# Four-head attention units written out with the next unit's first scores last, and the bands' convolution beside the top-k projection

### Which function is being tuned?

```python
# L1: 4 heads of 32 channels over n = 4096 pixels
scores = jnp.einsum('bhdn,bhdm->bhnm', q, k) * scale
attn = jax.nn.softmax(scores, axis=-1)
out = jnp.einsum('bhnm,bhdm->bhdn', attn, v)

# L2: four quarters of the image, one low band and three high bands of 32 x 32
ll = (x1 + x2 + x3 + x4) * 0.5
lh = (-x1 - x2 + x3 + x4) * 0.5
hl = (-x1 + x2 - x3 + x4) * 0.5
hh = (x1 - x2 - x3 + x4) * 0.5
high = jnp.concatenate([lh, hl, hh], axis=1)
ll_out = _sparse_attn(ll, ...)      # top-k attention, its projection, a group norm
high_out = _high_enhance(high, ...) # 3x3 depthwise convolution, group norm, silu, 1x1, group norm
x_rec = _iwt(ll + ll_out, high_out[:, :C], high_out[:, C:2 * C], high_out[:, 2 * C:])
```

### What was edited?

In a unit of L1 that has both `ua` and `ub`, the first scores of `ua` are issued after the last sums of `ub`; the loop over pairs of units on TensorE becomes straight code. In L2 two stages become one: the totals go to other PSUM banks, ScalarE scales the image at the stage's start, GpSimd writes the zeros, VectorE makes the bands after the first inverse, and TensorE runs the convolution in four pieces around the projection and the group norm's sums; VectorE's nine taps are split around the norm.

```diff
--- before.py
+++ after.py
@@ -251,6 +251,7 @@
         gn_stats, gn_sums, gn_var, gn_sd, gn_ready = events("gn_stats", "gn_sums", "gn_var", "gn_sd", "gn_ready")
         o2_taken, o2_divided, o2_made, ao_done = events("o2_taken", "o2_divided", "o2_made", "ao_done")
         dw2_made, pw2_made, ho_made = events("dw2_made", "pw2_made", "ho_made")
+        pad_zeroed, pad_made, folded = events("pad_zeroed", "pad_made", "folded")
         u1_made, u1_copied, u2_ready, u2_made, u2_copied, u3_ready = events(
             "u1_made", "u1_copied", "u2_ready", "u2_made", "u2_copied", "u3_ready")
         (xp_made,) = events("xp_made")
@@ -276,7 +277,7 @@
         LOWEST, RANGE = -0.25 - 2.0 ** -12, 0.5 + 2.0 ** -11
 
         block = ctx.enter_context(nc.Block())
-        STAGES = 18
+        STAGES = 17
 
         def stage_end(eng, b, at):
 
@@ -431,6 +432,11 @@
                             a_tile(t, a_col).then_inc(L.tile_scored, 1)
                             t += 1
 
+                def first_scores():
+                    pe.wait_ge(L.tile_free, ua * TILES + (TILES + 2))
+                    pe.wait_ge(L.p_ready, ua * STEPS + 1)
+                    a_scores(0, a_col).then_inc(L.scored, 1)
+
                 for s in range(STEPS):
                     planned = (PAIR_PLAN if L is L0 else TILE_PLAN)[s] if ua is not None else 0
                     tiles(min(planned, 1))
@@ -443,10 +449,8 @@
                                     last = mm(PS[at:at + 2, i, r * BLK:(r + 1) * BLK], NHL[:, 4 * i + r, :], k("ident"),
                                               start=True, stop=True)
                                 last.then_inc(L.tile_scored, 1)
-                        if s == STEPS - 1:
-                            pe.wait_ge(L.tile_free, ua * TILES + (TILES + 2))
-                            pe.wait_ge(L.p_ready, ua * STEPS + 1)
-                            a_scores(0, a_col).then_inc(L.scored, 1)
+                        if s == STEPS - 1 and (L is L0 or ub is None):
+                            first_scores()
                     if ub is not None and s + 1 < STEPS:
                         pe.wait_ge(L.p_ready, ub * STEPS + (s + 2))
                         b_scores(s + 1, b_col).then_inc(L.scored, 1)
@@ -454,6 +458,8 @@
                     if ub is not None:
                         b_sums(ub, s)
                     tiles(max(planned - 2, 0))
+                if L is L1 and ua is not None and ub is not None:
+                    first_scores()
 
             pe_at = [0]
             with pe.Fori(0, nb) as b:
@@ -540,7 +546,7 @@
                     return dict(b_scores=l1_scores(p), b_sums=l1_sums(p))
 
                 unit(L1, 96, ua=u1, a_col=0, **a1(0))
-                with pe.Fori(0, NCH - 1) as q:
+                for q in range(NCH - 1):
                     unit(L1, 96, ua=u1 + q * 2 + 1, a_col=q * CH, **a1(1), ub=u1 + q * 2, b_col=q * CH, **b1(0))
                     unit(L1, 96, ua=u1 + q * 2 + 2, a_col=q * CH + CH, **a1(0), ub=u1 + q * 2 + 1, b_col=q * CH, **b1(1))
                 unit(L1, 96, ua=u1 + (2 * NCH - 1), a_col=N - CH, **a1(1), ub=u1 + (2 * NCH - 2), b_col=N - CH, **b1(0))
@@ -677,25 +683,29 @@
                     last.then_inc(gn_sums, 1)
 
                 for j in range(4):
-                    mm(PS[:, j, :], k("zsel"), O2[:, j // 2, chunk(j % 2)], start=True, stop=True).then_inc(z2_spread, 1)
+                    mm(PS[:, 4 + j, :], k("zsel"), O2[:, j // 2, chunk(j % 2)], start=True, stop=True).then_inc(z2_spread, 1)
+
+                def convolve(g, t):
+                    pe.wait_ge(pad_made, b * 3 + (g + 1))
+                    for tap in range(9):
+                        src = PAD[g].rearrange("p (y x) -> p y x", x=S2 + 2)[:, 16 * t + tap // 3:16 * t + tap // 3 + 16,
+                                                                          tap % 3:tap % 3 + S2]
+                        last = mm(PS[:, 2 * g + t, :].rearrange("p (y x) -> p y x", x=S2),
+                                  DG[:, (9 * g + tap) * 128:(9 * g + tap + 1) * 128], src,
+                                  start=(tap == 0), stop=(tap == 8))
+                    last.then_inc(dw2_made, 1)
+
+                convolve(0, 0)
+                convolve(0, 1)
                 pe.wait_ge(o2_divided, b + 1)
                 for t in range(2):
                     for g in range(2):
                         last = mm(PS[:, 4 + t, :], w("proj2")[:, g * C:(g + 1) * C], O2[:, g, chunk(t)],
                                   start=(g == 0), stop=(g == 1))
                     last.then_inc(o2_made, 1)
+                convolve(1, 0)
                 group_sums(0, 1, "g4")
-                stage_end(pe, b, pe_at)
-
-                for g in range(2):
-                    for t in range(2):
-                        for tap in range(9):
-                            src = PAD[g].rearrange("p (y x) -> p y x", x=S2 + 2)[:, 16 * t + tap // 3:16 * t + tap // 3 + 16,
-                                                                              tap % 3:tap % 3 + S2]
-                            last = mm(PS[:, 2 * g + t, :].rearrange("p (y x) -> p y x", x=S2),
-                                      DG[:, (9 * g + tap) * 128:(9 * g + tap + 1) * 128], src,
-                                      start=(tap == 0), stop=(tap == 8))
-                        last.then_inc(dw2_made, 1)
+                convolve(1, 1)
                 group_sums(1, 3, "g12")
                 stage_end(pe, b, pe_at)
                 for o in range(3):
@@ -977,12 +987,11 @@
                     act.wait_ge(gn_var, b * 5 + (g + 1))
                     go(SDG[:, 0:tiles], VAR[:, 0:tiles], ACT.Sqrt, bias=EPS6).then_inc(gn_sd, 1)
 
+                go(XHB, X[:, :], ACT.Copy, scale=0.5).then_inc(xh2_made, 1)
                 group_sd(0, 1)
                 act.wait_ge(gn_ready, b * 5 + 1)
                 go(AO.rearrange("p (t n) -> p t n", t=2), PS[:, 4:6, :], ACT.Identity,
                    bias=SH(0)[:, 0:1], scale=SC(0)[:, 0:1]).then_inc(ao_done, 1)
-                go(XHB, X[:, :], ACT.Copy, scale=0.5).then_inc(xh2_made, 1)
-                stage_end(act, b, act_at)
                 group_sd(1, 3)
                 act.wait_ge(gn_ready, b * 5 + 2)
                 for g in range(3):
@@ -1081,6 +1090,9 @@
                             for i in range(2):
                                 nc.gpsimd.memset(KS2[m][i][96:98, :], 1.0)
                         pool.drain()
+                    if n == 13:
+                        for g in range(3):
+                            nc.gpsimd.memset(PAD[g], 0.0).then_inc(pad_zeroed, 1)
                     if n == STAGES - 1:
 
                         for g in range(NCH):
@@ -1523,36 +1535,31 @@
                 def stat(i, n):
                     return BST[:, i * 6 * n:(i + 1) * 6 * n].rearrange("p (c six) -> p c six", six=6)
 
-                for j in range(4):
+                def inverse(j):
                     dve.wait_ge(z2_spread, b * 4 + (j + 1))
-                    v.reciprocal(RC2[:, j // 2, chunk(j % 2)], PS[:, j, :])
-                dve.drain()
-                for g in range(2):
-                    tt(O2[:, g, :], O2[:, g, :], RC2[:, g, :], ALU.mult)
-                dve.drain().then_inc(o2_divided, 1)
-                for t in range(2):
-                    dve.wait_ge(o2_made, b * 2 + (t + 1))
-                    v.bn_stats(BST[:, 6 * t:6 * t + 6], PS[:, 4 + t, :])
-                dve.drain().then_inc(xin_free, 1)
-                group_norm(0, 1, lambda i: stat(i, 2), w("agn_g"), w("agn_b"))
-                dve.wait_ge(ao_done, b + 1)
-                tt(LL, LL, AO, ALU.add)
-                for g in range(3):
-                    v.memset(PAD[g], 0.0)
-                dve.drain()
+                    v.reciprocal(RC2[:, j // 2, chunk(j % 2)], PS[:, 4 + j, :])
+
+                inverse(0)
                 dve.wait_ge(xh2_made, b + 1)
                 q00, q10, q01, q11 = quarter(XHB, 0, 0), quarter(XHB, 1, 0), quarter(XHB, 0, 1), quarter(XHB, 1, 1)
                 tt(half(TMPB[0]), q00, q10, ALU.add)
                 tt(half(TMPB[1]), q01, q11, ALU.add)
                 tt(half(TMPB[2]), q10, q00, ALU.subtract)
-                tt(half(TMPB[3]), q11, q01, ALU.subtract)
+                tt(half(TMPB[3]), q11, q01, ALU.subtract).then_inc(folded, 1)
+                dve.wait_ge(pad_zeroed, b * 3 + 3)
+                dve.wait_ge(folded, b + 1)
+                dve.sem_inc(wait_passed, 1)
+                tt(inner(0), half(TMPB[1]), half(TMPB[0]), ALU.subtract).then_inc(pad_made, 1)
+                tt(inner(1), half(TMPB[2]), half(TMPB[3]), ALU.add).then_inc(pad_made, 1)
+                tt(inner(2), half(TMPB[3]), half(TMPB[2]), ALU.subtract).then_inc(pad_made, 1)
+                for j in range(1, 4):
+                    inverse(j)
                 dve.drain()
-                tt(inner(0), half(TMPB[1]), half(TMPB[0]), ALU.subtract)
-                tt(inner(1), half(TMPB[2]), half(TMPB[3]), ALU.add)
```

(21 more changed lines are left out.)

### What did one profiled run look like?

The page is one execution under the profiler, slowest core; times in us unless marked ns, Lnnn a source line. Parts: engine busy times, 40 slices in busy tenths (PEclk is TensorE's granted clock), DMA queues, the critical chain, the costliest instruction groups (busy, mean ns, idle before and its releaser), DMA issues.

```text
span 10660.1 us, 134800 instructions
## 1 busy us (share of the span) xinstructions
PE 7747.2 (73%) x34952; PEld 2278.7 (21%) x34952; DVE 6993.0 (66%) x12088; ACT 4952.5 (46%) x6300; POOL 3395.7 (32%) x1535
## 2 busy tenths in 40 slices
PE   8889995336888999533698899953369889995336
PEld 2222221003222222100322222210032222221003
DVE  5367775885536777588553677758855367775885
ACT  3334554762333555576233355557623335554762
POOL 5634451000463445100046344510004634441000
PEclk9989998668998999866899899976689989997667
DMA  0000000000000000000000000000000000000000
GB/s 23 4 22 1 1 1 1 0 1 8 9 3 22 1 1 1 1 0 1 8 9 6 19 1 1 1 0 0 1 8 9 8 17 1 1 1 0 0 1 8
DMA packets 20509, 54.25 MB, mean 5 GB/s; under 512 B 6304, under 2 KB 6304, under 8 KB 18592
## 3 DMA queue, kind: packets, MB, share of 16 engines
q1 hardware_dynamic: 10656, 33.21, 1.0%
q10 hardware_dynamic: 9216, 12.60, 0.5%
HBM read 12.23 MB, written 8.39 MB: 2 GB/s over the span
## 4 chain that ended last, share of the span: by engine, by line
PE 55%; DVE 18%; issue 15%; ACT 5%; POOL 3%; DVEq 3%; ACTq 2%; DMA 0%; POOLq 0%; SPq 0%; PEldq 0%
PE PS L358 18%; PE PS L379 9%; DVE SM L1116 7%; PE PS L387 7%; POOL ARENA L1051 3%; PE PS L340 2%; ACT XIN L924 2%; PE PS L350 2%; PE PS L351 1%; PE PS L443 1%; DVE XIN L1385 1%; PE PS L761 1%; PE PS L695 1%; PE PS L341 1%; DVE ARENA L1392 1%
## 5 line engine op out<-in xcount | busy, mean ns | idle before, releaser
L1116 DVE TENSOR_REDUCE SM<-PS 128x1 f32<-128x512 f32 x5120 | 3346.4, 687 | 1559.0 <-PE PS L379 961.7
L786 ACT ACTIVATE ARENA<-PS 128x1024 f32<-128x1024 f32 x2560 | 2614.9, 1023 | 3079.3 <-PE PS L387 1952.4
L1075 POOL TENSOR_TENSOR ARENA<-ARENA 128x1024 f32<-128x1024 f32 x896 | 2112.7, 2358 | 2386.6 <-ACT ARENA L786 1844.7
L379 PE MATMUL PS<-ARENA 96*128 96x512 f16 x4096 | 1612.2, 405 | 324.1 <-DVE SM L1116 248.9
L358 PE MATMUL PS<-ARENA 128*32 128x512 f32 (+1 forms) x10240 | 1662.2, 615 | 67.6 <-ACT ARENA L786 61.0
L924 ACT ACTIVATE XIN<-ARENA 128x1024 f16<-128x1024 f32 x1056 | 1197.3, 1137 | 481.3 <-DVE ARENA L1397 404.2
L1051 POOL TENSOR_TENSOR ARENA<-ARENA 128x1024 f32<-128x1024 f32 x480 | 1129.2, 2352 | 849.5 <-ACT ARENA L786 826.7
L387 PE MATMUL PS<-ARENA 98*128 (+1 forms) x4096 | 1246.3, 387 | 5.5 <-DVE ARENA L1131 3.5
L1090 POOL COPY ARENA<-X 128x512 f32<-128x512 f32 x32 | 19.4, 613 | 3387.2 <-DVEq L285 3340.6
L379 PEld LDWEIGHTS PS<-ARENA 96*128 (+1 forms) x4096 | 376.2, 97 | 2171.2 <-issue 1796.1
L358 PE MATMUL PS<-ARENA,SM 128*32 128x512 f32 (+1 forms) x4736 | 645.2, 603 | 18.3 <-POOL ARENA L1051 18.3
(11 more groups left out here) (266 smaller groups left out, 7788.6 us busy)
## 6 DMA issues: line engine op xcount, KB each, us to landing
ARENA<-XIN SPq DMA_DIRECT2D x192, 64.0 KB, 2.1
ARENA<-XIN ACTq DMA_DIRECT2D x192, 64.0 KB, 2.1
XIN<-x_dram SPq DMA_DIRECT2D x4, 2048.0 KB, 8.0
out_dram<-X SPq DMA_DIRECT2D x4, 2048.0 KB, 8.7
W<-weights_dram SPq DMA_DIRECT2D x1, 2211.5 KB, 8.0
K<-consts_dram SPq DMA_DIRECT2D x1, 1536.0 KB, 11.3
```

Of the source, the lines that this page charges most:

```text
L379: return mm(PS[:, t % 2, :], QS[h][0:96, bass.ds(col + r * BLK, BLK)], KS[h][0:96, chunk(m)], start=True, stop=True)
L786: go(P[s % 4].rearrange("p (i n) -> p i n", i=2), PS[:, 2 + 2 * (s % 2):4 + 2 * (s % 2), :], ACT.Exp, scale=scale).then_inc(L.p_ready, 1)
L1075: nc.gpsimd.tensor_tensor(PSUMS[j % 3], P[2 * j % 4], P[(2 * j + 1) % 4], ALU.add).then_inc(L1.p_summed, 1)
L1116: v.tensor_reduce(MX[:, t // 8, t % 8:t % 8 + 1], PS[:, t % banks, :], AX.X, ALU.max).then_inc(L.tile_free, 1)
```

### What were the times without the change?

| what | value |
|---|---|
| median of three runs | 10654.97 us |
| profiled execution: its time, its span | 10661.96 us, 10660.1 us |
| TensorE / VectorE / ScalarE / GpSimd busy, share of the span | 73% / 66% / 46% / 32% |
| TensorE busy and granted clock, 900 to 1000 us (L1) | 94.15 us, 1.00 |
| the same, 1000 to 1100 us (L1, with the loop's back edge at about 1022) | 91.66 us, 0.97 |
| start of a unit inside the loop body, start of its sixth block of sums | 956.38, 974.97 us |
| start of a unit behind the back edge, start of its sixth block of sums | 1024.19, 1045.64 us |
| last sums before the back edge: start, length of the last entry | 1021.00, 1.04 us |
| half scale of the image on ScalarE (L984) | 3.60 us |
| one addition of quarters or of a band on VectorE (L1545 to L1552) | 1.22 us busy, one each 1.13 us |
| zeros of one padded band on VectorE (L1541) | 1.02 us, three of them |
| eight taps of the third band on VectorE (L1561) | 10.81 us |

### What did the forecast say?

The prediction took TensorE as the limit in the four-head attention, over 91% busy. Its terms: 10655 - 110 (writing out) + 57 (moved scores) - 88 (convolution) = 10514 us, range 10435 to 10610.

### Faster or slower?

Change in run time: -1.6%.

The changed kernel takes 10488.61 us (median of four runs, 10484.53 to 10492.82), against 10661.61 us for the kernel before in the same set of runs. The ratio is 0.9836, 95% interval 0.9823 to 0.9848: 173 us faster.

What follows compares the result with a forecast made beforehand.

Steps and rivals of the forecast that it cites:

- Writing out: Four-head attention: TensorE's units as straight code lose nearly all of the back edges' cost; 110 us gained.
- the loop's 24 jumps back: Four-head attention loop: TensorE stands still at each back edge with nothing to wait for, 51.6 us in all.
- the low clock behind them: Attention, after each back-edge gap: granted clock dips, unit runs 2.9 us late by its sixth block; up to 70 us.
- The moved scores: Attention borders: scores issued after the sums delay the second exponential about 0.95 us at 15 borders of 4 images; 57 us lost.
- The convolution: Beside the projection: starts at about 2422.6, last statistics end near 2464, 22 us earlier; 88 us gained in four images.
- the convolution's last quarter: Convolution beside the projection: its final piece and the five later taps end near 2462, the last statistics near 2464.
- the forecast's way to the slower side: Attention: each of 60 borders' new stall also drops the clock, 2.9 us more each; 10688 us, chance of slower 0.03.

### Why the time fell, and which steps of the forecast held

The change made the kernel 173 us faster (10661.6 to 10488.6 us), and the main cause is that TensorE's loop over pairs of attention units was written out. That line alone took the kernel from 10665.1 to 10485.3 us, and the attention stage from 4395.9 to 4214.9 us. The convolution beside the projection gave 80.2 us more, and the moved first scores took about as much away: with them put back ahead of the last sums the changed kernel takes 10406.2 us. In the stages that the change leaves alone the profiled executions differ by 13.2 us the other way; what makes that up is not shown.

**Writing out: right way, too small, and one term was missing.** The forecast took 110 us: 51.6 us in which TensorE stood still at the loop's 24 jumps back, and most of 24 x 2.9 us for the low clock behind them. Written out it was 181.0 us. Two costs are in that:

- *The jumps, 104.4 us* (4395.9 against 4291.5 us, with the units written out but the query columns still taken from a register). That is 4.35 us a jump, so for the jumps alone the forecast's 110 us was close. Their make-up was another: TensorE's idle time in the stage fell by 27.4 us (364.6 to 337.2) and not by 51.6, as standing still at a jump partly took the place of other waits, and its busy time fell by 77.1 us (4031.4 to 3954.4). The low clock is a part of the latter. TensorE is at its lower level for 330 us of this stage in the kernel before and for 245 us without the jumps; at half speed that makes some 42 us, an estimate, and what the other 35 us are stays open. The clock is seen in windows of the kernel before, ahead of a jump, just behind it and the 2.1 us that TensorE stood still there, and later (start and end, length, then busy us and instructions of TensorE, its weight loads, VectorE, ScalarE and GpSimd, then the granted clock; 1.00 is the level of 2.4 GHz, 0.50 that of 1.2 GHz, and 0.73 a mean of both):

```profile
1010.00:1021.00 11.00, 10.77 (x76) 3.50 (x76) 5.55 (x12) 4.94 (x6) 2.36 (x1) 1.00 0.01 1
...
1024.19:1037.00 12.81, 11.69 (x40) 2.72 (x40) 8.52 (x13) 4.93 (x5) 4.70 (x2) 0.73 0.00 1
1037.00:1060.00 23.00, 21.61 (x121) 5.33 (x120) 17.16 (x27) 12.03 (x13) 14.14 (x6) 1.00 0.01 1
```

- *The columns from the loop's register, 76.6 us*, which the forecast did not have at all (4291.5 against 4214.9 us, the units written out in both, with the columns from a register and as constants). In the loop each score product had a register instruction ahead of it to make its address, and the wait on a semaphore stood at that instruction instead of at the product's weight load. In the kernel before, such an instruction starts at 957.539 behind a wait and its weight load at 957.644, 0.105 us later. By as much the waits grew: written out with constants, 628 waits ahead of score tiles last 0.12 to 0.14 us; with register columns there are 579 of 0.24 to 0.26 us in their place. In all, TensorE's idle time ahead of the score tiles is 293.9 us with register columns and 232.4 us with constants. These 61.5 us, a fifth of it, were a wait for TensorE's own queue, though the profile puts them down to VectorE, and the forecast took them as given. The listed waits alone, 266.0 and 133.5 us, would make it half, as the list leaves out the shortest. Idle time ahead of the sums is shorter in return, so that the stage's idle time differs by 41.2 us; the other 35.4 us are TensorE's busy time.

The two hang together. With constant columns inside the loop the attention stage took 4216.9 us although its 24 jumps were still there, and the median jump took 0.215 us instead of 3.392; code loading fell from 6.46 to 2.85 MB. With four units in that loop's body instead of two, still with constants, the jump took 3.484 us, 5.49 MB were loaded, and the stage took 4238.1 us, 21.2 us more for 8 jumps. So the jump is dear because the body is loaded again, and the register instructions had made the body that long: from one jump to the next the traces have 1884 instructions of TensorE and 9 packets of code before, 1628 and none with constant columns, 3254 and 14 or 15 with four units. The Trainium skill, "Runtime: NRT & Kernel Launch", section "Instruction fetch mechanics", says that a taken branch whose target lies outside the current window of two pages (256 instructions each) forces a fetch by DMA before execution goes on. The trace agrees on the fetch, with 3.392 us against 0.215 us for the same branch, but not on the window: the body of 1628 instructions jumped back without a fetch, and the measurement decides. "Advanced Engine Details and Errata" of the Trainium skill, section "Control Flow Timing", has about 108 ns for a compare and branch; the trace shows 215 ns for a taken one without a fetch, and that is the number to use here.

**The moved scores: the mechanism held, the size was low.** The forecast said that scores issued behind the last sums push the first exponential, the copies and the second exponential back, so that the next unit's sums wait: 0.95 us at 60 borders, 57 us (0.87 us by the two times that it was taken from). They cost 77.4 us in the changed kernel's attention stage (4293.6 against 4216.2 us), 1.29 us a border; moved alone, in the kernel with the loop, they cost 64.3 us there. At a border of the changed kernel the next unit's first sums (949.16) wait 1.12 us for ScalarE's second exponential; with the scores put back they wait 0.33 us, for VectorE. Pairs of units take 63.83 + 65.05 us instead of 62.64 + 64.10, so a plain border costs 0.95 or 1.19 us, and the rest is in two effects. The unit at an image's end is longer by some 1.2 us more than that. And two of an image's units take some 65.4 us where their like takes 63.83; the first of these in the first image runs from 1140 to 1205, and there the clock dips (two windows of 100 us, columns as above):

```profile
1000.00:1100.00 100.00, 92.14 (x539) 25.28 (x538) 69.99 (x115) 52.60 (x54) 48.83 (x21) 1.00 0.00 1
1100.00:1200.00 100.00, 93.17 (x533) 24.96 (x534) 72.72 (x120) 51.38 (x52) 51.84 (x22) 0.98 0.00 1
```

That is the forecast's way to the slower side (each border's stall also drops the clock), and it came true at 8 of the 60 borders.

**The convolution: right in the gain, not in what ends the stage.** The forecast was that the convolution, moved beside the projection and its norm, lets the last statistics end 22 us earlier in each image, 88 us in all. They came 21.9 us earlier, and the stage 20.0 us an image, 80.2 us in all. The forecast had the convolution's last quarter and VectorE's later taps both end about 51 us into the stage and the statistics at about 53. The quarter ended at 47.8 us, and VectorE's own work, the taps, an addition and the statistics, lasted to 53.7. TensorE thus stood idle for 6.93 us ahead of the 18 small products of the norm's sums, where it had stood idle for 1.76 us before. They took 4.00 us at a granted clock of 0.50 (1.2 GHz), against 2.17 us at 1.00 (2.4 GHz) before: 1.8 us of the gain went there.

The sum, 110 - 57 + 88 = 141 us, came near 173 us in part by luck: the gain from writing out was 71 us larger than forecast, because a term was missing, and the cost of the moved scores, in the same stage, 20 us larger, so that the two errors partly cancelled.

### What carries over to other kernels?

On an engine whose queue is the limit, look at what the loop's register does to each instruction: an address made from it costs an instruction ahead of every product and takes the product's wait, and in the profile this cost is partly put down to another engine (here 61.5 of 76.6 us stand as idle time ahead of the score tiles, which the profile puts down to VectorE). Read the whole idle time of a line beside its listed waits, as the list leaves out the shortest. Look also at the branch's own row and at the bytes of code loaded: in these runs a long body was loaded anew at each jump and a shorter one was not, so either a shorter body or straight code removes the stall. Where two edits go into one stage, time them apart; here the second one gave back 77 of the 181 us that the first had gained.

### What was not expected of the hardware?

- The cost of a jump back on TensorE is all or nothing with the body's length in these runs: 0.215 us with 1628 instructions from one jump to the next, 3.392 us with 1884, 3.484 us with 3254 (medians).
- Constant columns alone, with the loop kept, gave the whole 179 us of the attention stage (4395.9 to 4216.9 us), though the number of jumps and of products stayed the same.
- A reload is worth more than its idle time: with four units in the body, 17.2 us of waiting for nothing went with 21.2 us of stage time; with the register columns 51.6 us went with 104.4 us.
